# One-hots of the experts' own slots in two operations, slot products of the first half beside the second

**Trace summary.** The page is one execution under the profiler, slowest core; times in us unless marked ns, Lnnn a source line. Parts: engine busy times, 40 slices in busy tenths (PEclk is TensorE's granted clock), DMA queues, the critical chain, the costliest instruction groups (busy, mean ns, idle before and its releaser), DMA issues.

```text
span 50.8 us, 1445 instructions
## 1 busy us (share of the span) xinstructions
PE 43.4 (85%) x445; PEld 40.4 (80%) x445; DVE 33.5 (66%) x177; ACT 23.1 (45%) x83; POOL 32.9 (65%) x76
## 2 busy tenths in 40 slices
PE   1999999996799999979799999999999999994000
PEld 1998789984798998959687998999999999972000
DVE  1007946999389799699985979787584886472000
ACT  0075655797699899400033256146146146400000
POOL 3781598927405982765777777777777777677610
PEclk9999999999999999999999999999999999999965
DMA  0398359999999999600676222767766671111110
GB/s 0 81 364 196 33 147 403 330 304 347 387 343 290 306 343 383 221 34 13 198 133 193 56 56 56 263 145 256 232 211 244 174 266 53 52 48 48 40 49 13
DMA packets 9848, 9.29 MB, mean 183 GB/s; under 512 B 1972, under 2 KB 7103, under 8 KB 9837
## 3 DMA queue, kind: packets, MB, share of 16 engines
q1 hardware_dynamic: 8312, 7.09, 45.4%
q0 software_dynamic: 640, 1.23, 9.4%
q10 hardware_dynamic: 885, 0.84, 4.9%
HBM read 6.29 MB, written 1.22 MB: 148 GB/s over the span
## 4 chain that ended last, share of the span: by engine, by line
DMA 26%; PE 24%; DVE 16%; issue 12%; POOL 9%; ACT 2%; POOLq 2%; DVEq 2%; ACTq 0%
DMA token_rows<-rows 12%; PE bank L1105 9%; DMA gat<-token_rows,src_row 8%; PE bank L1131 7%; DMA x_sb<-in_x 7%; POOL out L419 6%; DVE s_sb L631 3%; PE bank L1022 2%; DVE hT L847 2%; POOL rstd L340 2%; POOLq L62 2%; DVE nsmax L636 2%; DVE xs L837 2%; PE bank L1015 2%; DVE stats L606 2%
## 5 line engine op out<-in xcount | busy, mean ns | idle before, releaser
L419 POOL DMA_INDIRECT out<-y_sb,dst_row x10 | 9.9, 989 | 3.6 <-issue 2.6
L933 PE MATMUL bank<-ones_bf 128*128 128x128 bf16 x130 | 10.6, 239 | 1.1 <-DVE ones_bf L598 1.1
L414 POOL DMA_INDIRECT gat<-token_rows,src_row x9 | 9.0, 1004 | 3.4 <-issue 2.1
L933 PEld LDWEIGHTS bank<-ones_bf 128*128 128x128 bf16 x130 | 9.5, 109 | 1.3 <-DVE ones_bf L598 1.1
L540 ACT COPY xsT<-bank 128x128 f32<-128x128 f32 x10 | 2.7, 266 | 13.8 <-PE bank L1093 12.7
L1131 PE MATMUL bank<-w_sb,hT 128*128 128x128 f32 x56 | 7.9, 281 | 0.0
L1105 PE MATMUL bank<-xsT,w_sb 128*128 128x128 f32 x56 | 7.5, 277 | 0.1
L1131 PEld LDWEIGHTS bank<-w_sb,hT 128*128 128x128 f32 x56 | 6.9, 191 | 0.3
L1105 PEld LDWEIGHTS bank<-xsT,w_sb 128*128 128x128 f32 x56 | 6.8, 193 | 0.2 <-ACT xsT L540 0.2
L340 POOL TENSOR_TENSOR rstd<-varp,half 128x4 f32<-128x4 f32 x4 | 4.1, 1029 | 4.3 <-DVE varp L681 2.6
L847 DVE TENSOR_SCALAR hT<-bank,b1T 128x128 f32<-128x128 f32 x14 | 4.3, 345 | 2.5 <-PE bank L1105 2.5
(11 more groups left out here) (174 smaller groups left out, 86.0 us busy)
## 6 DMA issues: line engine op xcount, KB each, us to landing
w_sb<-in_L_ffn_w SPq DMA_DIRECT2D x9, 256.0 KB, 6.0
w_more<-w_sb SPq DMA_DIRECT2D x6, 256.0 KB, 2.9
w_sb<-in_L_ffn_w SPq DMA_DIRECT2D x1, 1024.0 KB, 8.2
w_sb<-in_L_ffn_w SPq DMA_DIRECT2D x1, 768.0 KB, 4.9
token_rows<-rows ACTq DMA_DIRECT2D x2, 276.0 KB, 5.6
x_sb<-in_x SPq DMA_DIRECT2D x2, 256.0 KB, 3.4
b_wide<-in_L_ffn_b SPq DMA_DIRECT2D x1, 512.0 KB, 8.4
b_more<-b_wide SPq DMA_DIRECT2D x3, 64.0 KB
```

The costliest lines, as they stand in the source:

```text
L414: pool.indirect_dma_start(gat[:, j, :], None, rows_dram, bass.IndirectOffsetOnAxis(src_row[:, j:j + 1], 0)).then_inc(gathered[j], 16)
L419: pool.indirect_dma_start(out_dram, bass.IndirectOffsetOnAxis(dst_row[:, j:j + 1], 0), y_sb[:, j, :], None, bounds_check=N - 1, oob_is_err ...
L933: pe.matmul(to[:, 0:P], ones_bf[:, :], ones_bf[:, :], start=True, stop=True)
```

**Old kernel.**

| what | value |
|---|---|
| median of 3 runs | 52.9 us |
| profiled execution's own time | 52.62 us |
| its span in the profile | 50.8 us |
| PE (TensorE matmul) busy | 43.4 us, 85% |
| DVE (VectorE) busy | 33.5 us, 66% |
| POOL (GpSimd) busy | 32.9 us, 65% |
| ACT (ScalarE) busy | 23.1 us, 45% |
| chain that ended last: DMA token_rows<-rows | 12% |
| chain that ended last: DMA gat<-token_rows,src_row | 8% |

**Computes.**

```python
x = x + xattn(layernorm(x), ctx, Wq, bq, Wk, bk, Wv, bv)
xf = layernorm(x).reshape(-1, 128)
scores = softmax(xf @ gate_w + gate_b)
topk_s, topk_i = top_k(scores, 2)
wf = einsum('ske,sk->se', one_hot(topk_i, 8), topk_s)   # weight of each chosen expert, 0 elsewhere
out = zeros_like(xf)
for i in range(8):
    wi = wf[:, i:i + 1]
    h = relu(xf * wi @ w1[i] + b1[i])
    out = where(wi > 0, h @ w2[i] + b2[i], out)     # the highest chosen expert wins
return x + out
```

**Change tried.** The comparison of slot numbers with ranks is issued as two operations, each over half of the token tiles. The four products of each half wait for that half alone. Ahead of them 11 warming products are issued in place of 17. The home one-hots still wait for both halves.

```diff
-... WARM_RANK, WARM_HOME, WARM_TURN = 28, 8, 40, 3, 17, 8, 5
+... WARM_RANK, WARM_HOME, WARM_TURN = 28, 8, 40, 3, 11, 8, 5
...
-            dve.tensor_tensor(own_hot[:, :, :, :], slot_iota[:, :, :, :], over_slots(rank16), ALU.is_equal).then_inc(own_hot_ready, 1)
-            dve.wait_ge(own_hot_ready, 1)
+            for half in range(2):
+                at = slice(half * T // 4, (half + 1) * T // 4)
+                dve.tensor_tensor(own_hot[:, at], slot_iota[:, at], rank16[:, half * T // 2:(half + 1) * T // 2].rearrange(
+                    "p (h u) -> p h u", u=2).unsqueeze(2).to_broadcast([P, T // 4, P, 2]), ALU.is_equal).then_inc(own_hot_ready, 1)
+            dve.wait_ge(own_hot_ready, 2)
             dve.wait_ge(chosen_first_ready, 1)
...
             keep_warm(WARM_RANK, bank[0])
 
-            pe.wait_ge(own_hot_ready, 1)
             pe.wait_ge(chosen_token_ready, B)
             for t in range(T):
+                if t % (T // 2) == 0:
+                    pe.wait_ge(own_hot_ready, t // (T // 2) + 1)
                 ins = pe.matmul(own_slot, own_hot[:, t // 2, :, t % 2], chosen_token[:, t], start=t == 0, stop=t == T - 1)
             ins.then_inc(own_ps, 1)
```

More of the change, by code:

```diff
@@ L242, in xattn_moe_kernel @@
         late_slot = bank[3][:, P:P + 5 * T].rearrange("p (k j) -> p k j", k=5)
-        WARM_START, WARM_CTX, WARM_ROUTER, WARM_PART, WARM_RANK, WARM_HOME, WARM_TURN = 28, 8, 40, 3, 17, 8, 5
+        WARM_START, WARM_CTX, WARM_ROUTER, WARM_PART, WARM_RANK, WARM_HOME, WARM_TURN = 28, 8, 40, 3, 11, 8, 5
         block = ctx.enter_context(nc.Block())
```

**Outcome.** New time over old: 1.021, so slower.

The kernel became slower: 53.7 us (median of 6 runs, 53.18 to 54.06) against 52.66 us (6 runs, 52.01 to 53.96); the ratio is 1.021, 95% interval 1.013 to 1.030, so that it is slower is clear, and whether by over 2% is not. The profiled execution took 53.71 us, its span is 51.9 us; before it was 52.62 and 50.8 us, so the trace holds the whole loss, 1.1 us.

The account below looks back on a forecast made before the run. The store of the rows ahead of the first gather, not the one-hots, was taken to bound the stretch; the terms summed to 0 us on the path that sets the end, give or take 0.1, so 52.9 us, range 52.4 to 53.5.

Parts of the forecast that it names:

- a term put at nothing: First gather: its data reach VectorE at 27.31 us, with 0 us change on the path that sets the end.
- The way to slower that I named: Missing warming products halve TensorE's clock over slot and home products and first expert: near 56 us; slower by over 2%: 0.05.
- TensorE's wait ahead of the slot products: Between ranks and slot products: with six warming products gone, TensorE idles some 0.35 us before the first slot product.
- the two one-hots: On VectorE after the ranks: one operation of 0.69 us becomes a pair of 0.75 to 0.8, 0.05 to 0.1 more.
- the gather's indices: Written after the first home half on the same engine: not earlier, rather 0.1 us later, with 0.9 us of slack.
- the store ended the gather's wait: Ahead of the first gather: its 0.92 us wait is for the store of the rows, which the change does not touch.
- the first turn: Turn of the first expert's rows at 25.09 us: moves by up to 0.1 us, taken up by later idleness.

Follow-up runs that it names:

- the copy ahead of the gather: The kernel before with one small GpSimd copy (128x8, about 0.2 us) ahead of the first gather; 52.73 us, ratio 1.004.

**Why the prediction was wrong.**

The forecast was no change, 52.9 us in a range of 52.4 to 53.5; the kernel took 53.7 us, 2.1% more than before.

**The main cause** is the six missing warming products, and not through warmth. With 11 products in place of 17 and nothing else changed, the kernel took 54.12 us, 2.6% more; with the one-hots in two operations and 17 products it took 52.64 us, no change. What the products do to the time goes through the DMA engines. In the four kernels that had all the warming products of the kernel before, a 16 KB fetch of instructions began at 23.25 to 23.84 us; in the five with six fewer, at the ranks or at 16 us, and nothing in their place, it began at 24.55 to 25.64, and where expert 0's weights were still being loaded at their old place it fell among them. One DMA engine of the 16 then finished its share of the weights 1.3 us behind the others (27.50 against 26.22), and its share of the first gather as late: of the 16 counts that make up the gather's landing, 15 had come by 27.06 us and the last came at 28.37. Before, the last came at 27.28. All later work of TensorE hangs on these rows and takes 18.53 us from there in both kernels. With six products taken out at 16 us, far from the slots, the kernel took 53.56 us; with the load of the weights put behind the gather, the changed kernel took 52.55 us and the difference was gone.

The Trainium skill states on "Runtime: NRT & Kernel Launch", section "Instruction fetch mechanics", that an engine's instructions come in blocks of 16 KiB, by a DMA queue of its sequencer while the block before still runs, at a cost that is mostly hidden. The trace agrees on the block, 16,384 bytes a packet of queue 8, and shows no wait of TensorE at that time that the kernel before did not have; but the cost was not hidden from the gather, which took 1.01 us longer where the block fell on the load.

**The step that failed** is a term put at nothing: the forecast had the first gather's rows reach VectorE at 27.31 us as before, since the store ahead of it was untouched and its indices had slack, and gave no reason why the gather itself should take as long as before. Its start did stay (23.52 against 23.44). Its length did not: 4.85 us in place of 3.84, so the rows came at 28.39. The gather lands with the last of its 16 counts, so the engine that is held longest sets it.

The Trainium skill, "DMA: Bandwidth & Descriptors", section "Why a DMA increments its semaphore by 16 and not by 1", states that each engine taking part counts the semaphore up by one and that only the full 16 means that all data have landed. The trace agrees: the first gather has 16 packets of data, 16 closing ones and 16 counts, and its landing is at the last count, 28.37 us, 1.31 after the fifteenth.

**The way to slower that I named** was the right part of the change by the wrong mechanism: the missing products were to halve the clock, for about 56 us. The granted clock stayed at 1.00 from 22 to 27 us, and TensorE's wait ahead of the slot products was 0.33 us where I had put 0.35. No other way to slower was named: that instructions which compute nothing have to be fetched through the DMA engines was not weighed.

**What held.** The split is worth nothing, 52.64 us with it alone: the two one-hots took 0.77 us (forecast 0.75 to 0.8), the gather's indices came 1.48 us after the ranks as against 1.47, since they stand behind a home one-hot on the same engine, and the store ended the gather's wait as before. I had allowed 0.1 us for the first turn; it came 4.17 us after the ranks in both.

**What stays open.** When the fetch starts was not settled. With six products put back at 12 us it began at 24.27 us, which is on the load as well, and the kernel stayed at 53.5 us. With 24 instructions that only look at a semaphore it began at 24.11 us, but these delayed the slots themselves and the clock fell, so the 54.16 us say nothing. Nor does it start at a fixed place in the stream: the trace lists 499 to 501 of TensorE's instructions as begun by then in the four kernels with all products, 527 to 534 in the five with six fewer, and 527 with the six back at 12 us. The trace does not name the engine that carries a packet: that the late engine is the one with the fetch is inferred, from one count of the gather's semaphore being 1.31 to 1.74 us late in the five traces whose fetch lay on the load from end to end against 0.12 and 0.09 in the two whose fetch met neither the load nor a gather, and from the loss going when the load goes. A fetch that met only the load's first part did no harm to the time: over its first 0.7 us the last count was 0.84 us late (the split alone, 52.64 us), over its first 0.5 us 0.08 late (the copy ahead of the gather, 52.73 us). That queue 8 carries TensorE's instructions is inferred from two kernels that differ from the one before in TensorE's products alone, and in which that packet moved by 1.9 and 2.2 us.

**What to carry to other kernels.**

Instructions that compute nothing are still fetched: taking some out of a stream moved the next fetch here, from 23.46 to 25.24 us, and where a transfer on the critical path shares its DMA engines with a bulk load, look in the queue rows for an instruction packet that falls among them. Ask of each load beside a critical transfer whether it must run just then: put behind the first gather, the 512 KB here cost nothing and made the time the same with 11 products as with 17. And before a gain of a tenth of a microsecond is sought in a chain, see which wait ends it: here the store held the gather 0.8 us beyond its indices.

**What the runs showed of the hardware that I had not expected.**

- A transfer over 16 DMA engines is as late as the worst of them: one 16 KB packet of 0.99 us went with one late engine, 1.31 us behind the other 15, and with a gather that took 1.01 us longer, at a mean DMA share of 0.81 from 25 to 27 us.
- Instructions that only look at a raised semaphore are dear on TensorE: 24 of them started 0.106 us apart, and the slot products began 2.33 us after the ranks, against 0.90 without them.
- With that, TensorE idled 1.76 us ahead of the slot products, and the granted clock, still 1.00 from 23 to 24 us, was 0.50, the level of 1.2 GHz, in the whole stretch from 25 to 27: 12 home products took 1.46 us where they take 0.87 at full clock.
- SyncE's issue of the second half of the weights took 1.12 us in the kernel before and 0.44 in the changed one, and the time did not follow: with 0.44 in the kernel with the split alone it was 52.64 us.
